# Value projections by pairs of heads, token rows gathered from one table, three output tables, and more of w1 stored as bf16

**Profile.** The page is one execution under the profiler, slowest core; times in us unless marked ns, Lnnn a source line. Parts: engine busy times, 40 slices in busy tenths (PEclk is TensorE's granted clock), DMA queues, the critical chain, the costliest instruction groups (busy, mean ns, idle before and its releaser), DMA issues.

```text
span 2580.2 us, 31354 instructions; the slowest of 8 cores (2513.4 to 2580.2 us)
## 1 busy us (share of the span) xinstructions
PE 2015.9 (78%) x10291; PEld 943.8 (37%) x10480; DVE 696.0 (27%) x1291; ACT 662.3 (26%) x1241; POOL 802.3 (31%) x802
## 2 busy tenths in 40 slices
PE   4888888889699888986675777969697888777383
PEld 1444444434144333432232333424343434333231
DVE  0133333322733202020021122212132222212158
ACT  0344444421223020201102222313232322222131
POOL 1111111000700155651112344526263635434213
PEclk9877777889799999998898988979898988888787
DMA  9699999645993465758669998897999798898963
GB/s 156 132 216 184 175 175 163 115 71 101 105 115 58 64 140 113 149 107 169 138 153 201 219 195 161 163 206 147 194 169 216 136 216 176 158 205 176 171 230 126
DMA packets 139225, 404.14 MB, mean 157 GB/s; under 512 B 43360, under 2 KB 48880, under 8 KB 125120
## 3 DMA queue, kind: packets, MB, share of 16 engines
q0 software_dynamic: 108000, 334.11, 72.6%
q1 hardware_dynamic: 31072, 68.02, 8.3%
HBM read 955.24 MB, written 150.37 MB: 428 GB/s over the span
## 4 chain that ended last, share of the span: by engine, by line
DMA 42%; PE 34%; issue 9%; DVE 7%; POOL 4%; ACT 2%; another core or an unknown queue 1%; DVEq 0%; ACTq 0%; SPq 0%; POOLq 0%
DMA yl<-ysb,meta_i 23%; PE pA L504 7%; PE pA L341 5%; DMA dns<-dn 5%; PE pA L437 4%; DMA w2s<-w,widx 4%; DMA ups<-up 4%; PE pB L517 3%; DMA w1s<-w,widx 3%; PE pA L469 2%; DMA x0b<-xkv 2%; PE pA L547 2%; PE pC L517 1%; DVE sprob L978 1%
## 5 line engine op out<-in xcount | busy, mean ns | idle before, releaser
L547 PE MATMUL pA<-w1s,xT 128*128 128x512 bf16 x1479 | 376.6, 408 | 112.2 <-DMA w1s<-w,widx 108.0
L1289 POOL DMA_INDIRECT yl<-ysb,meta_i x95 | 158.7, 1670 | 529.9 <-DMA yl<-ysb,meta_i 418.3
L547 PEld LDWEIGHTS pA<-w1s,xT 128*128 128x128 bf16 x1520 | 152.9, 104 | 297.1 <-issue 161.1
L504 PE MATMUL pA<-x1b,ups 128*128 128x512 bf16 x1003 | 227.0, 384 | 29.8 <-DMA ups<-up 28.7
L560 PE MATMUL pC<-w2s,hT 128*128 128x512 bf16 x728 | 191.3, 417 | 65.2 <-DMA w2s<-w,widx 63.8
L560 PE MATMUL pB<-w2s,hT 128*128 128x512 bf16 x743 | 191.7, 411 | 60.7 <-DMA w2s<-w,widx 57.6
L768 ACT ACTIVATE hT<-pT 128x1024 bf16<-128x1024 bf16 x95 | 97.3, 1024 | 434.6 <-PE pT L535 434.6
L762 ACT ACTIVATE ubuf<-pA 128x512 f32<-128x512 f32 x190 | 113.5, 597 | 329.3 <-PE pA L547 329.3
L1057 DVE TENSOR_TENSOR hb<-ubuf 128x512 bf16<-128x512 f32 x190 | 128.5, 689 | 207.6 <-ACT ubuf L762 207.6
L517 PE MATMUL pB<-interb,dns 128*128 128x512 bf16 x502 | 124.2, 401 | 54.9 <-DMA dns<-dn 54.3
L504 PEld LDWEIGHTS pA<-x1b,ups 128*128 128x128 bf16 x1024 | 100.0, 99 | 156.4 <-issue 42.3
(11 more groups left out here) (205 smaller groups left out, 2746.6 us busy)
## 6 DMA issues: line engine op xcount, KB each, us to landing
b<-w POOLq DMA_DIRECT2D x64, 512.0 KB, 33.0
xst<-xs SPq DMA_DIRECT2D x95, 256.0 KB
ups<-up POOLq DMA_DIRECT2D x32, 512.0 KB, 7.0
dns<-dn POOLq DMA_DIRECT2D x64, 256.0 KB, 4.3
xs<-zero POOLq DMA_DIRECT2D x9, 1792.0 KB, 40.2
wqh<-wq POOLq DMA_DIRECT2D x16, 512.0 KB, 23.1
acc<-xkv SPq DMA_DIRECT2D x4, 2048.0 KB, 20.2
yl<-zero POOLq DMA_DIRECT2D x2, 4096.0 KB, 40.9
```

The lines of the kernel that those rows point to most:

```text
L504: ins = t.matmul(pwin(b), ups[sl][:, c * 128:(c + 1) * 128], x1b[:, c * 1024 + w0:c * 1024 + w0 + 512], start=(c == 0), stop=(c == DC - 1))
L547: ins = t.matmul(pwin(b), xT[k % 2][:, lc * 128:(lc + 1) * 128], w1s[j][:, lc * 1024 + wi * 512:lc * 1024 + wi * 512 + 512], start=(lc == ...
L1289: g.indirect_dma_start(out=d_yl[k % NYL], out_offset=bass.IndirectOffsetOnAxis(ap=meta_i[:, 2 * n:2 * n + 1], axis=0), in_=ysb[k % NYB][:, ...
```

**Starting point.**

- time before, median of 3 runs: 2593.86 us (2591.29 to 2596.86)
- the profiled execution's own time: 2581.85 us
- its span on the slowest core (core 2): 2580.2 us; the eight cores 2513.4 to 2580.2 us
- PE busy: 2015.9 us (78%)
- DVE, ACT, POOL busy: 696.0, 662.3, 802.3 us
- DMA moved: 404.14 MB, mean 157 GB/s
- chain that ended last: DMA 42%, PE 34%, issue 9%, DVE 7%, POOL 4%

**Computes.**

```python
# attention: 16 heads of 128, window of 128 keys and the first 16 keys
q = (x @ Wq); kv_latent = x @ Wkv            # latent of 512
k = kv_latent @ Wk; v = kv_latent @ Wv
attn = softmax(where(mask, q k^T * scale, min)); x = layernorm(x + (attn @ v) @ Wo)
# feed-forward: 32 experts, 8 of them for each token (from 2 of 4 groups)
cw = ...                                     # T x 32 weights from sigmoid(x @ gate_w.T)
x_lat = x @ fc1_w.T                          # width 1024
h = relu2(einsum('tl,eil->eti', x_lat, w1)) * cw.T[:, :, None]
y_lat = einsum('eti,eli->tl', h, w2)
shared = relu2(x @ shared_up_w.T) @ shared_down_w.T
x = layernorm(x + shared + y_lat @ fc2_w.T)
```

**Change tried.** Values are projected for two heads at once, 256 columns to a matmul, and the pieces of the next head's projections are spread anew over the query tiles. The rows of `x_lat` are written in token order to one table in DRAM, and each block gathers its 128 rows from it by token with an indirect DMA on GpSimd's queue, five blocks ahead; they are no longer scattered, and no slots are cleared for them. There are three output tables instead of two, and a block's addition is issued ahead of the next load of w2. The third quarter of each w1 is also made bf16 in DRAM (32 copies of f32 to bf16 more, 96 instead of 64), these copies being issued among the up and down weights of the first three quarters of the shared expert. Down weights have four buffers instead of two, xT and hT one instead of two. In the tail, DVE does the ten output tiles that GpSimd did, and the table sums take two additions.

```diff
-NYL = 2
-ONGP = [2, 5, 8, 11, 14]
+NYL = 3
+NYT = 5
 NCH = 5
 CHAIN = 19
 NB = NCH * CHAIN
-NPRE = 64
+NPRE = 96
+NXB = 5
...
+PIECES = [[("k", 0), ("v", 0)], [("k", 1), ("v", 1)], [("k", 2), ("v", 2), ("v", 3)],
+          [("q", 0)], [("q", 1)], [("q", 2)], [("q", 3)], [("v", 4)]]
+
+
+def pieces(h, qt):
+    for kind, i in PIECES[qt]:
+        if kind == "v":
+            if h // 2 + 1 < NH // 2:
+                yield "v", h // 2 + 1, 5 * (h % 2) + i
+        elif h + 1 < NH:
+            yield kind, h + 1, i
...
-    d_xs = nc.dram_tensor("xs", [128, NB, 1024], BF16, kind="Internal").ap()
-    d_b1 = nc.dram_tensor("b1", [NE * 128, 4096], BF16, kind="Internal").ap()
+    d_xl = nc.dram_tensor("xl", [T, 1024], BF16, kind="Internal").ap()
+    d_b1 = nc.dram_tensor("b1", [NE * 128, 6144], BF16, kind="Internal").ap()
...
-    xst = [sb(f"xst{i}", [128, 1024], BF16, AB + 118784 + 2048 * i) for i in range(3)]
-    xT = [sb(f"xT{i}", [128, 1024], BF16, AB + 124928 + 2048 * i) for i in range(2)]
-    hb = sb("hb", [128, 1024], BF16, AB + 129024)
-    hT = [sb(f"hT{i}", [128, 1024], BF16, AB + 131072 + 2048 * i) for i in range(2)]
+    xst = [sb(f"xst{i}", [128, 1024], BF16, AB + 118784 + 2048 * i) for i in range(NXB)]
+    xT = sb("xT", [128, 1024], BF16, AB + 129024)
+    hb = sb("hb", [128, 1024], BF16, AB + 131072)
+    hT = sb("hT", [128, 1024], BF16, AB + 133120)
...
+            elif kind == "v":
+                t0 = i * 128
                 tn = min(128, TH - t0)
-                b = ["pA.0", "pA.1"][tt % 2]
-                if tt == 0:
-                    t.wait_ge(s_wv[sl], 16 * (h // 2 + 1))
-                take(b, ("v", h, tt))
+                b = ["pA.0", "pA.1"][i % 2 if h == 0 else i % 5 < 3]
+                if i == 0:
+                    t.wait_ge(s_wv[h % 2], 16 * (h // 2 + 1))
+                take(b, ("v", h, i))
...
-                    ins = t.matmul(pwin(b)[0:tn, 0:128],
+                    ins = t.matmul(pwin(b)[0:tn, 0:256],
                                    kvb[:, lc * TH + t0:lc * TH + t0 + tn],
-                                   wvh[sl][:, lc * 128:(lc + 1) * 128],
+                                   wvp[h % 2][:, lc * 256:(lc + 1) * 256],
                                    start=(lc == 0), stop=(lc == LC - 1))
...
-            if g < NH * NQT and g // NQT + 1 < NH:
-                for ti in (2 * (g % NQT), 2 * (g % NQT) + 1):
-                    if ti < 15:
-                        proj(g // NQT + 1, ti)
+            if g < NH * NQT:
+                for piece in pieces(g // NQT, g % NQT):
+                    proj(*piece)
...
-            v.wait_ge(s_yt[tt], 16 * NYL)
+            y0, y1, y2 = yt[tt % NYT]
+            v.wait_ge(s_yt[tt % NYT], 16 * NYL * (tt // NYT + 1))
+            v.tensor_tensor(y0[:, :], y0[:, :], y1[:, :], ALU.add).then_inc(s_ysum, 1)
             if tt >= 4:
                 produced(v, ("yT", tt - 4))
-            v.tensor_tensor(ybf[tt % 4][:, :], yt[tt][0][:, :], yt[tt][1][:, :], ALU.add
+            v.wait_ge(s_ysum, 2 * tt + 1)
+            v.tensor_tensor(ybf[tt % 4][:, :], y0[:, :], y2[:, :], ALU.add
                             ).then_inc(s_ysum, 1)
...
-        ondv = [m for m in range(DC) if m not in ONGP]
         for m in range(DC):
             tail_add(1, m)
             if m == 1:
                 tail_shift(0)
-            if 2 <= m < 2 + len(ondv):
-                tail_out(0, ondv[m - 2])
+            if m >= 2:
+                tail_out(0, m - 2)
+        tail_out(0, DC - 2)
+        tail_out(0, DC - 1)
         tail_var(1)
         tail_shift(1)
-        for m in ondv:
+        for m in range(DC):
             tail_out(1, m)
 
...
-                r = slice(i // 2 * 128, i // 2 * 128 + 128)
-                c = slice(i % 2 * 2048, i % 2 * 2048 + 2048)
+                e, j = (i // 2, i % 2) if i < 64 else (i - 64, 2)
+                r = slice(e * 128, e * 128 + 128)
+                c = slice(j * 2048, j * 2048 + 2048)
                 g.dma_start(d_b1[r, c], d_w1[r, c]).then_inc(s_pre, 16)
             made[0] += n
...
-            if h >= 3:
-                n0, n1 = NB * (h - 3) // 13, NB * (h - 2) // 13
-                g.dma_start(d_xs[:, n0:n1], zero[:, :].unsqueeze(1)
-                            .to_broadcast([128, n1 - n0, 1024])).then_inc(s_zero, 16)
-            if h in (2, 4):
+            if h in (2, 4, 6):
                 g.dma_start(d_yl[h // 2 - 1].rearrange("(p b) (h l) -> p (b h) l", p=128, h=2),
                             zero_f[:, :].unsqueeze(1).to_broadcast([128, 16, 512])
                             ).then_inc(s_zero, 16)
...
-                out=w1s[k % NCH][:, 0:4096], out_offset=None, in_=d_b1,
+                out=w1s[k % NCH][:, 0:6144], out_offset=None, in_=d_b1,
                 in_offset=bass.IndirectOffsetOnAxis(ap=widx[:, n:n + 1], axis=0),
                 bounds_check=last_w, oob_is_err=False).then_inc(s_w1[k % NCH], 16)
             g.indirect_dma_start(
-                out=w1s[k % NCH][:, 4096:8192], out_offset=None, in_=d_w1h,
+                out=w1s[k % NCH][:, 6144:8192], out_offset=None, in_=d_w1q,
                 in_offset=bass.IndirectOffsetOnAxis(ap=widx2[:, n:n + 1], axis=0),
                 bounds_check=last_h, oob_is_err=False).then_inc(s_w1[k % NCH], 16)
...
+        def load_x(k):
+            n = listed(k)
+            g.indirect_dma_start(
+                out=xst[k % NXB][:, :], out_offset=None, in_=d_xl,
+                in_offset=bass.IndirectOffsetOnAxis(ap=meta_i[:, 2 * n:2 * n + 1], axis=0),
+                bounds_check=last_tok, oob_is_err=False).then_inc(s_xst[k % NXB], 16)
+
         def send(c):
-            tt = c // 8
-            g.indirect_dma_start(
-                out=d_xs.rearrange("p n l -> (p n) l"),
-                out_offset=bass.IndirectOffsetOnAxis(ap=slots[:, c:c + 1], axis=0),
-                in_=xlt[:, tt * 1024:(tt + 1) * 1024], in_offset=None,
...
         for S4 in range(4):
             if S4 == 1:
                 g.wait_ge(s_rt, RT_END)
-                g.wait_ge(s_zero, 16 * (NYL + 1 + 13))
-                read_out(g, ("fc1", NQT - 1, 0))
-                read_out(g, ("fc1", NQT - 1, 1))
+                g.wait_ge(s_zero, 16 * (NYL + 1))
             for mi in range(8):
                 gi = 8 * S4 + mi
                 sl = mi % 2
                 if gi >= 2:
                     produced(g, ("up", gi - 2, 1))
                 g.dma_start(ups[sl][:, :], d_up[gi]).then_inc(s_up[sl], 16)
+                if S4 < 3:
+                    precast(1)
                 if S4 in (1, 2):
                     send(32 * (S4 - 1) + 2 * mi)
                     send(32 * (S4 - 1) + 2 * mi + 1)
                 if S4 == 3 and mi == 0:
-                    g.wait_ge(s_xs, 16 * 128)
+                    g.wait_ge(s_xs, 16 * 64)
+                    g.wait_ge(s_xl, 16 * NQT)
                     g.wait_ge(s_pre, 16 * NPRE)
                     load_w1(0)
                 if S4 == 3 and mi == 1:
                     load_w2(0)
+                    g.wait_ge(s_meta, 16)
+                    g.wait_ge(s_const, 6 + NXB)
+                    for k in range(NXB):
+                        load_x(k)
                 if S4 == 3 and mi == 2:
                     load_w1(1)
             for mo in range(DC):
-                sl = mo % 2
-                if mo >= 2:
-                    produced(g, ("dn", S4, mo - 2))
+                sl = mo % 4
+                if S4 == 0 and mo == 2:
+                    g.wait_ge(s_zero, 16 * (NYL + 1))
+                    produced(g, ("lgT",))
+                if mo >= 4:
+                    produced(g, ("dn", S4, mo - 4))
                 elif S4 > 0:
-                    produced(g, ("dn", S4 - 1, DC - 2 + mo))
+                    produced(g, ("dn", S4 - 1, DC - 4 + mo))
                 g.dma_start(dns[sl][:, :], d_dn[mo][:, 1024 * S4:1024 * S4 + 1024]
                             ).then_inc(s_dn[sl], 16)
+                if S4 < 3 and mo in (3, 8, 13) and made[0] < NPRE:
+                    precast(1)
                 if S4 in (1, 2):
                     send(32 * (S4 - 1) + 16 + mo)
                 if S4 == 3 and mo == 1:
@@ -1281,6 +1324,8 @@
             g.wait_ge(s_spill[2 * k - 5], 64)
...
                 load_w1(k + NCH)
+            if k + NXB < NB:
+                load_x(k + NXB)
             if k > 0:
-                produced(g, ("w2", k - 1))
+                add_y(k - 1)
                 if k - 1 + NCH < NB:
                     load_w2(k - 1 + NCH)
-                add_y(k - 1)
             if k > NB - NCH:
...
-        nong = 0
-        for wi in range(2):
-            g.wait_ge(s_trow, 2 * wi + 2)
-            c = slice(wi * 512, wi * 512 + 512)
-            for m in ONGP:
-                o = outst[wi][m][:, :]
-                g.tensor_tensor(o, acc[:, m * 1024 + wi * 512:m * 1024 + wi * 512 + 512],
...
+        for tt in range(NQT):
+            read_out(y, ("fc1", tt, 0))
```

(135 more changed lines are left out.)

63 lines of the change are left out of this document (25 added, 38 removed).

**Predicted.** It took transfers to bound the loop (DMA engines busy 94%), with GpSimd's queue as second limit. Terms of -70 (loop), -25, -35, +10 and +25 sum to -95 us, from 2594 to about 2500 us, range 2430 to 2570.

**After the run.** New time over old: 0.9136, so faster.

The changed kernel takes 2369.12 us (median of 4 runs, 2365.79 to 2372.22) against 2592.57 us before: ratio 0.9136, 95% interval 0.9118 to 0.9154, about 224 us less. The prediction was 2500 us, with a range of 2430 to 2570.

What follows compares the result with a forecast made beforehand.

Steps and rivals of the forecast that it cites:

- -25 us forecast: Attention: 320 value matmuls of 256 columns take 48 us instead of 72.4, and 10 us of bubbles shrink: -25 us.
- -35 + 10 us forecast: Shared expert: four down-weight buffers remove most of 54 us of PE waits, -35 us; added copies delay up weights, +10 us.
- this cancelling: Shared expert: the 32 added copies stand in for the scattered rows, leaving only +10 us for queueing ahead of up weights.
- -55 for bytes: Loop: source bytes of a loaded expert fall from 7 MB to 6.5 MB, about 7%, giving 55 us.
- -15 for the queue: Loop: third table and earlier addition loosen GpSimd's queue; with DMA engines nearly full, only 15 us.
- +25 us forecast: Tail: DVE takes ten tiles from GpSimd; the third table adds 4 MB of reads and eight additions: +25 us.
- the price of the ten tiles: Tail: DVE, busy 67.2 of 81 us, takes ten GpSimd tiles, five in the exposed part; within the +25 us.
- The way to the other side: Loop and shared expert: late gathers, up weights delayed 3 us for 24 tiles, plus tail: about 2610 us; slower 0.09.

**Why the prediction was wrong.**

The direction was right, and the time fell 224 us where 94 were forecast. The main cause of the miss, and the largest part of the result, is what the rows by token took away outside the loop. With the rows of x_lat scattered to slots as before, the changed kernel took 0.9622 of the time before instead of 0.9136 (xT and hT were doubled and the row buffers three again, too): 126 of the 224 us hang on this one part: by stages 66 us in the attention, 30 to 33 in the shared expert and 17 to 28 in the loop. The 66 us come only together with the new order of the attention, as the table below shows. (Of two figures for one effect, here and below, one is taken against the changed kernel, whose trace was taken in another session, the other against a kernel on the same chip whose change does not touch that stage.) The forecast gave it no term of its own: it set the scatter against the added copies and left the clearing out.

**The attention, -25 us forecast, -64 us measured.** The forecast priced the value matmuls alone (640 of 128 columns against 320 of 256), and that price was nearly right: 72.4 us became 50.5 us (158 ns each where it had estimated 150), and with the values head by head alone the attention took 18 to 24 us more. The step that failed is what it left out. It did not ask what the clearing of the slots, some 25 MB of writes that the diff removes there, did to transfers that kept the DMA engines busy for 86% of the stretch, nor at what clock PE ran. The old attention had two limits of almost the same length. Its order left the long query matmuls in the last two of eight tiles and mostly short value matmuls in those before; over the stage PE ran at 0.77 of full speed on core 2, and its 512-column query matmuls took 435 ns on average, against 380 ns after. PE was busy 395 of 465 us. The DMA engines were busy for 0.86 of the same 465 us, which is 400 us; without the clearing it is 311 us with the old order (0.68 of 458) and 320 us with the new one (0.82 of 390). Each part of the change takes one limit away:

| attention, us (median of the cores) | slots cleared | slots not cleared |
|---|---|---|
| old order, values head by head | 530 | 527.5 |
| new order, values by pairs | 525 | 466 |

Either alone is worth 3 to 5 us, which is no more than stages differ from session to session, both together 64. (The first of the four is the kernel before, which clears two output tables; the others clear three, 4 MB more. In the changed kernel those 4 MB were worth 10 us.) Of the 61 us that the new attention gives without the clearing, 37 to 43 come from spreading the pieces (527.5 to 490 us, with the values still head by head) and 18 to 24 from the pairs. That the order acts through the clock is read from the granted clock on core 2: 0.78 with the old order, 0.90 with the pieces spread and the values head by head, 0.92 with the pairs. From the first of these to the second PE's busy time fell by 65 us, from 400 to 335 us, for the same matmuls. Here are four stretches of core 2: in the kernel before among value matmuls and, 12 us later, among long query matmuls, then 50 us early in the attention, before and after.

```profile
301.00:307.00 6.00, 5.67 (x39) 2.98 (x36) 2.94 (x14) 3.63 (x12) 0.00 (x0) 0.50 1.03 217
313.00:319.00 6.00, 5.70 (x33) 2.67 (x30) 1.17 (x5) 1.75 (x5) 0.01 (x1) 1.00 0.97 110
```

```profile
100.00:150.00 50.00, 45.10 (x263) 22.69 (x265) 16.43 (x70) 22.07 (x69) 5.18 (x9) 0.73 1.00 208
```

```profile
100.00:150.00 50.00, 46.04 (x310) 24.88 (x314) 22.27 (x95) 27.32 (x83) 5.98 (x10) 1.00 1.01 208
```

The DMA engines are as busy in all four, so the transfers don't make the clock. "TensorE: Matmul & The Clock Gate" of the Trainium skill says, in "Part 1: The HAM clock gate", that the clock of the array takes one of two levels (1.2 and 2.4 GHz) by how busy it has been recently. The trace agrees with the two levels: the first stretch has 0.50 and the second 1.00 of full speed, and between them PE ran 15 query matmuls of 512 columns in a row. It adds that an engine with little idle time can be held at the lower one: PE was busy 5.67 of 6 us in the first and 5.70 of 6 us in the second.

**The shared expert, -35 + 10 us forecast, -57 us measured.** The forecast let the 32 added copies stand in for the scattered rows, as if both were hidden. The copies cost 10 to 14 us, about as forecast (without them 491 us instead of 501, or instead of 505 on the same chip). The step that failed is this cancelling: the scatter was not hidden. With it the stage took 534 us, so its removal gave about 33 us (30 against 505 us on the same chip). What is left of the 57 us, about 34 us, fits the four buffers of down weights (forecast 35): PE's waits for down weights on core 2 fell from 68 us (54.3 + 13.7) to 16.0 us, and were 25 us (24.1 + 0.9) with four buffers and the scatter. No run tried these buffers alone.

**The loop, -55 for bytes and -15 for the queue, -89 us measured (-117 on the slowest core).** The bytes were sized about right: with half of w1 as bf16 the loop took 55 us more than in the changed kernel (980 us), and 45 us more than on the same chip with all of the change but the values by pairs (990 us). The queue was undersized: "since the DMA engines are nearly full already, I count only 15 us", but with two tables the loop took 41 us more (30 on the same chip), at a DMA share of 0.93 instead of 0.97 on core 2. A share near full is no proof that nothing can be gained by issuing earlier. The gathers, of which nothing was expected in the loop, are worth 28 us there (17 on the same chip): rows of empty slots are not moved, and the DMA engines moved 203 MB in the loop of core 2 with scattered rows and 194 MB with gathered ones. The three effects, each measured by taking it back, sum to 124 us by the first measure and to 92 us by the second, where the loop lost 89; whether they overlap stays open. What each would give alone in the kernel before is not measured, nor what the addition ahead of the load of w2 gives by itself.

**The tail, +25 us forecast, +4 us measured.** The third table costs its 10 us (125 us with two tables, 135 with three). The step that failed is the price of the ten tiles. To move ten output tiles from GpSimd to DVE did not cost time; with two tables the tail is 6 us shorter than before. In the kernel before, a DVE tensor_tensor of 128x512 f32 on an output tile took 1.15 to 1.75 us while GpSimd worked on another, and 0.68 to 0.69 us otherwise, 1018 ns on average; in the changed kernel it takes 684 ns. So the first and the second of the two operations on the tiles together take 44.0 us for 32 tiles where they took 44.3 us for 22. The forecast took DVE's 67.2 us of 81 as work, while part of it was two engines in each other's way. "SBUF — State Buffer" of the Trainium skill has this rule in "SBUF: two separate sides": a DVE operation with two SBUF inputs and a GpSimd operation that reads SBUF lock each other out of a shared port pair. The numbers here agree with it.

**The way to the other side** (gathers late behind weight loads, up weights late behind the copies, 2610 us) was half true and harmless. On core 2 PE waits 161 us for gathered rows, but it waited 229 us for w1 and w2 before (108.0 + 63.8 + 57.6). With the rows scattered, and so read back by another queue, PE waited 1.4 us for rows and 204 us for w1 and w2 (53.1 + 87.6 + 62.8), and the loop was longer: with the DMA engines at 0.97 to 0.98 the wait only goes to another name. The copies did not delay up weights on balance: PE waited 28.2 us for them on core 2, and 28.7 us before.

**What to carry to other kernels.**

For every buffer that a change makes unnecessary, count also the transfers that prepare it, and price them in the stage where they run: here 25 MB of clearing, far from the code that uses the slots, decided a stage. Where two limits of a stage are nearly the same length, neither removal shows alone; look for a second limit (here a DMA share near full, and a granted clock of 0.77 with PE busy) before giving a part of a change no value or blaming it for none. A DMA share of 0.94 doesn't exclude 30 to 40 us of a loop of 1069 us from issuing transfers earlier.

**What the runs showed of the hardware.**

Two orders of nearly the same matmuls gave a granted clock of 0.78 and 0.90 over the attention (values head by head in both, no clearing), with PE busy 400 of 458 us and 335 of 419 us: the order with more idle time had the higher clock. With the old order the clock changed within a head, from 0.50 among value matmuls of 128 columns to 1.00 among query matmuls of 512, with PE equally busy. These are the DVE groups on output tiles in the tail of core 2, before and after (count | busy us, mean ns | idle before):

```profile
L1111 DVE TENSOR_TENSOR outst<-acc,rbc 128x512 f32<-128x512 f32 x22 | 22.4, 1018 | 0.1
...
L1319 POOL TENSOR_TENSOR outst<-acc,rbc 128x512 f32<-128x512 f32 x10 | 16.4, 1644 | 103.1 <-DVE mbc L1101 103.1
```

```profile
L1142 DVE TENSOR_TENSOR outst<-acc,rbc 128x512 f32<-128x512 f32 x32 | 21.9, 684 | 0.1
```

Ten tiles on GpSimd slowed the 22 on DVE by so much that they were worth nothing to the tail. These operations of core 2 before (start, us) show it one by one: beside GpSimd an operation on an output tile takes 1.75 us and behind it 0.68 us, while an addition that reads one operand from PSUM (pA) takes 0.67 us beside GpSimd too.

```profile
2513.53 1.44 POOL L1319 TENSOR_TENSOR outst<-acc,rbc 128x512 f32<-128x512 f32 x1
2513.77 1.75 DVE L1111 TENSOR_TENSOR outst<-acc,rbc 128x512 f32<-128x512 f32 x1
...
2516.60 1.71 POOL L1319 TENSOR_TENSOR outst<-acc,rbc 128x512 f32<-128x512 f32 x1
2517.11 0.67 DVE L1075 TENSOR_TENSOR acc<-acc,pA 128x512 f32<-128x512 f32 x1
...
2523.28 0.68 DVE L1111 TENSOR_TENSOR outst<-acc,rbc 128x512 f32<-128x512 f32 x1
```
